# An eight-core mixture, state-space, attention and expert block: a new order of work, zero products in TensorE's gaps, and convolution weights spread by TensorE

### What is the reference?

```python
# x: (32 sequences, 128 positions, 128 features), float32
# 1. mixture: 8 experts (top 2 of a softmax gate) and a shared one, width 64 each
y = sum_k w_k * (leaky(x @ w_gate[e_k]) * (x @ w_up[e_k])) @ w_down[e_k] + shared(x)
# 2. state-space block on layernorm(y), 256 inner channels, 16 states
u, res = split(norm(y) @ in_proj_w.T)
u = silu(causal_conv(u, conv_w, 4 taps) + conv_b)
dt, B, C = split(u @ x_proj_w.T)                      # 8, 16, 16
delta = softplus(dt @ dt_proj_w.T + dt_proj_b)
h[t] = exp(delta[t] * A) * h[t-1] + delta[t] * B[t] * u[t]   # for each of the 16 states
x = x + y + ((C[t] . h[t] + u * D) * silu(res)) @ out_proj_w.T
# 3. attention: 16 heads of 64, one shared key and value, causal + key mask + bias + a null key
a = layernorm(softmax(q @ k.T / 8 + bias) @ v @ Wo)
# 4. experts: 15 of width 128 (top 3 of a softmax gate) and a shared one, relu
x = x + sum_e cw[e] * (relu(a @ eW1[e] + eb1[e]) @ eW2[e] + eb2[e]) + relu(a @ sW1 + sb1) @ sW2 + sb2
```

### What was edited?

- All five orders and all banks are new. Group 0 now goes through mix and pre ahead of most of the mixture of groups 1 and 2; the last attention and the experts of group 0 stand in another place too.
- A number after `~` in TensorE's order asks for that many products of zeros ahead of the item, 101 in all at 20 places: bfloat16, 128 rows, 256 columns, into the bank that the item will overwrite. They wait only for the zeros and for that bank.
- conv_w comes as one row of 4 KB. TensorE multiplies a row of ones by it into two banks, and VectorE multiplies in_proj_w by these, in place of the DMA to 128 partitions (512 KB) and of GpSimd's product.
- The small weights lose two parts: dt_proj (now 9 rows) and three bias rows (now one row that a DMA spreads). The mask comes to two partitions in place of 128; GpSimd zeroes the rest ahead of it.

```diff
-mix.lg/0:2 mix.mB/0:3,4 mix.wB/0:5 mix.mA/0:6,7 mix.lg/1:2 mix.mC/2:3,4 mix.mC/1:5,6 mix.mA/1:7,2 mix.mB/1:3,4
-mix.wA/1:5 mix.wB/1:6 mix.wA/0:3 mix.lg/2:7 mix.moe/1:2 mix.mC/0:5,4 mix.mA/2:6,3 mix.moe/0:5 mix.xnT/1:4
-mix.mB/2:7,6 pre.u/1:2 mix.xnT/0:3 mix.wA/2:4 pre.u/0:7 pre.r/0:6 scan.skip/1:5 pre.bc/0:3 scan.skip/0:4 pre.bct/1:2
-pre.d/0:7 pre.bct/0:5 mix.wB/2:3 pre.bw/0:4 mix.moe/2:6 pre.bc/1:2 pre.r/1:5 pre.d/1:3 mix.xnT/2:7 scan.t0/0:4
-pre.u/2:2 pre.r/2:6 scan.t1/0:7 scan.t2/0:4 scan.t3/0:7 scan.t4/0:4 scan.t5/0:7 scan.t6/0:3 pre.bct/2:6 scan.t7/0:2
...
-ffn.xfT/2:1 ffn.y13/1:4 ffn.eb/1:2 ffn.y14/1:6 ffn.y15/1 ffn.lg/2:0 ffn.z0/2:3 ffn.z1/2:7 ffn.z2/2:1 ffn.z3/2:5
-ffn.z4/2:4 ffn.z5/2:6 ffn.z6/2:0 ffn.y0/2:2 ffn.y1/2:3 ffn.z7/2:7 ffn.z8/2:1 ffn.y2/2:5 ffn.y3/2:4 ffn.y4/2:6
-ffn.y5/2:2 ffn.z9/2:0 ffn.z10/2:7 ffn.cwT/2:3 ffn.y6/2:1 ffn.y7/2:5 ffn.y8/2:4 ffn.y9/2:0 ffn.y10/2:6 ffn.z11/2:7
-ffn.z12/2:3 ffn.z13/2:2 ffn.z14/2:1 ffn.y11/2:5 ffn.y12/2:4 ffn.z15/2:7 ffn.eb/2:3 ffn.y13/2:0 ffn.y14/2:2 ffn.y15/2
+mix.lg/0:2~7 mix.mA/0:3,4~5 mix.wB/0:5 mix.mB/0:6,7 mix.mC/0:2,3 mix.wA/0:6 set.cv0/0:7 set.cv1/0:2 mix.moe/0:3
+mix.lg/2:5 mix.lg/1:4 mix.mA/1:6,7 mix.xnT/0:2 mix.mC/1:5,3 pre.r/0:6 pre.u/0:2 mix.mB/1:7,4 pre.bct/0:6 pre.bc/0:2
+mix.wB/1:5 pre.d/0:7 mix.wA/1:2 pre.bw/0:6 mix.mC/2:4,5 mix.moe/1:3 mix.mB/2:7,2 scan.t0/0:6 scan.skip/0:4
+mix.mA/2:5,7 mix.xnT/1:3 scan.t1/0:2 scan.t2/0:5 scan.t3/0:4 pre.u/1:3 scan.t4/0:6 scan.t5/0:2 mix.wB/2:5
+scan.t6/0:4 scan.t7/0:6 mix.wA/2:5 pre.bc/1:2 scan.t8/0:3 scan.t9/0:7 pre.bct/1:4 pre.d/1:6 scan.t10/0:5
+scan.t11/0:2 mix.moe/2:3 scan.t12/0:7 scan.t13/0:5 scan.t14/0:2 scan.skip/1:4 scan.t15/0:6~3 scan.gT/0:7~11
+mix.xnT/2:5 scan.op/0:2~3 scan.t0/1:6 scan.t1/1:3~2 pre.u/2:7 pre.r/2:5 scan.t2/1:2 scan.t3/1:4 pre.r/1:6
+scan.t4/1:3 scan.t5/1:2 scan.t6/1:4 pre.bc/2:3~2 scan.t7/1:6 scan.t8/1:5 scan.t9/1:2 scan.t10/1:7~13 prj.xT/0:4
+pre.d/2:6 prj.k/0:3 prj.q0/0:5 scan.skip/2:4 scan.t11/1:2~4 prj.v/0:7 prj.q1/0:4 scan.t12/1:5 scan.t13/1:4~7
...
+ffn.y7/2:4 ffn.z9/2:1 ffn.z10/2:0 ffn.z11/2:3 ffn.y8/2:5 ffn.z12/2:6 ffn.y9/2:2 ffn.y10/2:1 ffn.z13/2:0 ffn.y11/2:4
+ffn.z14/2:3 ffn.y12/2:5 ffn.z15/2:6 ffn.y13/2:2 ffn.eb/2:1 ffn.y14/2:0 ffn.y15/2
 """,
...
-mix.exp/0 mix.mB/0 set.aneg/0 mix.mA/0 mix.mC/2 mix.exp/1 mix.mC/1 set.mask/0 mix.mB/1 mix.mA/1 set.bias/0 mix.mC/0
-mix.y/1 mix.norm/1 mix.exp/2 mix.mA/2 mix.xnT/1 mix.mB/2 mix.y/0 mix.norm/0 mix.xnT/0 pre.su/1 pre.su/0 scan.skip/1
-pre.bc/0 scan.skip/0 pre.r/0 pre.ab/0 pre.sp/0 pre.bw/0 scan.a0/0 mix.y/2 pre.bc/1 mix.norm/2 scan.a1/0 scan.a2/0
...
+mix.exp/0 mix.mA/0 mix.mB/0 mix.mC/0 mix.y/0 mix.norm/0 mix.mA/1 mix.xnT/0 mix.exp/2 mix.exp/1 pre.r/0 pre.su/0
+mix.mC/1 set.bias/0 mix.mB/1 pre.bc/0 set.aneg/0 pre.ab/0 pre.sp/0 pre.bw/0 mix.mC/2 scan.a0/0 scan.a1/0 scan.a2/0
+scan.a3/0 mix.y/1 mix.norm/1 mix.mB/2 scan.a4/0 mix.mA/2 scan.skip/0 mix.xnT/1 scan.a5/0 scan.a6/0 scan.a7/0
...
-set.zero/0 mix.lg/0 mix.pick/0 mix.mB/0 mix.wB/0 mix.mA/0 mix.lg/1 mix.mC/2 mix.pick/1 mix.mC/1 set.null/0 mix.mA/1
-mix.wA/1 mix.mB/1 mix.wB/1 mix.wA/0 mix.st/1 mix.mv/1 mix.mC/0 mix.lg/2 mix.xn/1 mix.st/0 mix.mA/2 mix.pick/2
-mix.mB/2 mix.mv/0 mix.xn/0 mix.wA/2 pre.bct/1 pre.bct/0 mix.wB/2 pre.de/0 pre.du/0 mix.st/2 mix.mv/2 scan.h0/0
-mix.xn/2 scan.h1/0 scan.h2/0 scan.h3/0 scan.h4/0 scan.r0/0 scan.h5/0 scan.r1/0 scan.r2/0 scan.r3/0 pre.de/1
...
+set.zero/0 mix.lg/0 mix.pick/0 mix.mB/0 mix.mC/0 mix.wB/0 mix.mA/0 mix.wA/0 set.cv0/0 set.cv1/0 mix.st/0 mix.mv/0
+mix.lg/2 mix.xn/0 mix.mA/1 mix.lg/1 mix.pick/2 mix.pick/1 set.null/0 pre.bct/0 mix.mB/1 mix.wB/1 mix.mC/1 pre.de/0
+mix.wA/1 pre.du/0 mix.mC/2 scan.h0/0 scan.h1/0 mix.st/1 mix.mv/1 scan.h2/0 mix.xn/1 mix.mB/2 scan.h3/0 scan.h4/0
+scan.r0/0 scan.h5/0 scan.h6/0 scan.r1/0 scan.h7/0 scan.h8/0 scan.r2/0 scan.r3/0 scan.h9/0 scan.r4/0 mix.wB/2
...
-set.diag/0 set.conv/0 set.bias/0 mix.xy/1 mix.xy/0 scan.b0/0 scan.b1/0 scan.b2/0 scan.b3/0 scan.b4/0 scan.b5/0
-scan.b6/0 mix.xy/2 scan.b7/0 scan.b8/0 scan.b9/0 scan.b10/0 scan.b11/0 scan.b12/0 scan.b13/0 scan.b14/0 scan.b15/0
-scan.b0/1 scan.b1/1 scan.b2/1 scan.b3/1 scan.b4/1 scan.b5/1 scan.b6/1 scan.b7/1 scan.b8/1 scan.b9/1 scan.b10/1
...
+set.diag/0 scan.b0/0 scan.b1/0 scan.b2/0 scan.b3/0 scan.b4/0 scan.b5/0 mix.xy/0 scan.b6/0 scan.b7/0 scan.b8/0
+scan.b9/0 scan.b10/0 scan.b11/0 scan.b12/0 scan.b13/0 scan.b14/0 scan.b15/0 scan.b0/1 scan.b1/1 scan.b2/1 scan.b3/1
+scan.b4/1 scan.b5/1 scan.b6/1 scan.b7/1 scan.b8/1 scan.b9/1 scan.b10/1 set.bias/0 scan.b11/1 mix.xy/1 scan.b12/1
+scan.b13/1 scan.b14/1 scan.b15/1 scan.b0/2 scan.b1/2 scan.b2/2 scan.b3/2 scan.b4/2 scan.b5/2 scan.b6/2 scan.b7/2
...
+def dummies():
+
+    counts = {}
+    for token in ORDER["PE"].split():
+        name, _, count = token.partition("~")
+        if count:
+            name, _, rest = name.partition("/")
+            counts[int(rest.partition(":")[0]), *name.split(".")] = int(count)
+    return counts
...
-         "null_v": 1, "xp": DI * ONE_ROW, "xpt": DI * (NS + B_FIRST), "r_w": ED, "dtw": DI * P, "rows": DH + NH + ED}
+         "null_v": 1, "xp": DI * ONE_ROW, "xpt": DI * (NS + B_FIRST), "r_w": ED}
...
+        dtw = sb("dtw", [DT_ROW + DTR + 1, DI * P])
+        dtw_t = dtw[DT_ROW:, :].rearrange("p (h m) -> p h m", h=DI)
+        rows = sb("rows", [P, DH + NH + ED])
+        null_rows, router_b = rows[:, 0:DH + NH], rows[:, DH + NH:]
+        conv_row = sb("conv_row", [1, TAPS * DI * P])
+        ones = sb("ones", [1, P])
...
-        conv_w = chain[:, 0:2].rearrange("p c n -> p (c n)").rearrange("p (k h m) -> p k h m", k=TAPS, h=DI)
...
+            "conv_w": (conv_row[:], A["conv_w"]),
-            "conv_w": (chain[:, 0:2].rearrange("p c n -> p (c n)"), A["conv_w"].to_broadcast([P, TAPS * DI * P])),
+            "dtw": (dtw[DT_ROW:, :], A["dtw"]),
-            "mask": (mask_u8[:], A["mask"].to_broadcast([P, NB * P])),
+            "rows": (rows[:], A["rows"].to_broadcast([P, DH + NH + ED])),
+            "mask0": (mask_u8[0:1, :], A["mask"]),
+            "mask1": (mask_u8[64:65, :], A["mask"]),
...
+                    if name[:4] == "mask":
+                        sp.wait_ge(consts, MASK)
...
-                if item == "conv":
-                    pool.wait_ge(loaded["in"], 16)
-                    pool.wait_ge(loaded["conv_w"], 16)
-                    pool.tensor_tensor(conv_t[:], conv_w, in_t[:, 0].unsqueeze(1).to_broadcast([P, TAPS, DI, P]),
-                                       ALU.mult).then_inc(*pool_set.done("conv"))
-                elif item == "diag":
...
+                elif item[:2] == "cv":
+                    i = int(item[2])
+                    dve.wait_ge(*pe_set.at(item))
+                    dve.wait_ge(loaded["in"], 16)
+                    dve.tensor_tensor(conv_t[:, 2 * i:2 * i + 2], in_t[:, 0].unsqueeze(1).to_broadcast([P, 2, DI, P]),
+                                      psum(0, "set", item)[:].rearrange("p (k h m) -> p k h m", k=2, h=DI),
+                                      ALU.mult).then_inc(*dve_set.done(item))
...
+                if item[:2] == "cv":
+                    i = int(item[2])
+                    pe.wait_ge(loaded["conv_w"], 16)
+                    pe.wait_ge(*dve_set.at("ones"))
+                    o = take(g, "set", item)
+                    product(o[:], ones[:], conv_row[:, i * 4 * P:(i + 1) * 4 * P]).then_inc(*pe_set.done(item))
+                    return
...
-                    pe.wait_ge(*pool_set.at("conv"))
+                    pe.wait_ge(*dve_set.at("cv0"))
+                    pe.wait_ge(*dve_set.at("cv1"))
...
+            def stay_awake(count, g, stage, item):
+                pe.wait_ge(*dve_set.at("zero_col"))
+                o = take(g, stage, uses_of(stage, item)[0])
+                for _ in range(count):
+                    pe.matmul(o[:, 0:2 * P], zero_col[:].to_broadcast([P, P]), zero_col[:].to_broadcast([P, 2 * P]),
+                              start=True, stop=True)
+
             todo = {"set": setup, "mix": mix, "pre": pre, "scan": scan, "prj": prj, "att": att, "ffn": ffn}
+            idle = dummies()
             for g, stage, item, _ in orders["PE"]:
+                if (g, stage, item) in idle:
+                    stay_awake(idle[g, stage, item], g, stage, item)
                 todo[stage](item, g)
```

More of the change, by code:

```diff
@@ L54 @@
[L54 to L68, removed]
@@ new lines @@
+pre.d/2:6 prj.k/0:3 prj.q0/0:5 scan.skip/2:4 scan.t11/1:2~4 prj.v/0:7 prj.q1/0:4 scan.t12/1:5 scan.t13/1:4~7
+scan.t14/1:2~7 prj.q2/0:5 prj.q3/0:3 scan.t15/1:4~2 att.S0/0:6,2 pre.bct/2:5 scan.gT/1:3 att.S1/0:4,7 scan.op/1:3
+scan.t0/2:6 scan.t1/2:2~8 scan.t2/2:3~2 prj.xT/1:5~9 prj.v/1:4~6 prj.k/1:7 prj.q0/1:5 scan.t3/2:6 prj.q1/1:4
+scan.t4/2:2 scan.t5/2:7 att.t0/0:5 att.t1/0:3 prj.q2/1:4 prj.q3/1:5 scan.t6/2:6 att.S0/1:2,4 att.t2/0:7 att.t3/0:3
+scan.t7/2:5 att.o0/0:6 scan.t8/2:7 scan.t9/2:2 att.o1/0:3 att.S1/1:5,7 att.S0/2:4,2 scan.t10/2:5 scan.t11/2:6
@@ new lines @@
```

(56 more changed lines are left out.)

61 lines of the change are left out of this document (28 added, 33 removed).

### What did one profiled run look like?

The page is one execution under the profiler, slowest core; times in us unless marked ns, Lnnn a source line. Parts: engine busy times, 40 slices in busy tenths (PEclk is TensorE's granted clock), DMA queues, the critical chain, the costliest instruction groups (busy, mean ns, idle before and its releaser), DMA issues.

```text
span 204.1 us, 3893 instructions; the slowest of 8 cores (199.2 to 204.1 us)
## 1 busy us (share of the span) xinstructions
PE 166.7 (82%) x1070; PEld 133.7 (66%) x1070; DVE 140.8 (69%) x495; ACT 130.5 (64%) x406; POOL 67.5 (33%) x86
## 2 busy tenths in 40 slices
...
DMA packets 5652, 11.58 MB, mean 57 GB/s; under 512 B 688, under 2 KB 2304, under 8 KB 5248
## 3 DMA queue, kind: packets, MB, share of 16 engines
...
## 4 chain that ended last, share of the span: by engine, by line
PE 50%; issue 17%; POOL 12%; ACT 9%; DVE 6%; DMA 3%; SPq 0%; POOLq 0%; DVEq 0%; ACTq 0%
PE bank L1041 26%; POOL chain L569 10%; ACT sc L735 5%; PE bank L1221 4%; PE bank L1231 4%; DMA w_gu<-in_gu 3%; PE bank L1240 3%; PE bank L1106 3%; PE bank L1167 2%; PE bank L1089 2%; PE bank L1212 2%; DVE sc L967 2%; DVE chain L919 1%; ACT bank L693 1%; DVE x_n L1005 1%
## 5 line engine op out<-in xcount | busy, mean ns | idle before, releaser
L569 POOL TENSOR_TENSOR chain<-du,rows_w 128x256 f32<-128x256 f32 (+1 forms) x48 | 42.7, 912 | 53.3 <-PE bank L1167 40.0
L919 DVE TENSOR_TENSOR_SCAN chain<-bank,chain 128x256 f32<-128x256 f32 (+1 forms) x48 | 39.7, 855 | 4.3 <-ACT bank L693 4.1
L693 ACT ACTIVATE bank<-delta,small 128x127 f32<-128x127 f32 (+1 forms) x96 | 33.7, 393 | 2.8 <-DVE chain L919 2.5
L1167 PE MATMUL bank<-ident,chain 128*128 128x128 f32 x128 | 26.1, 335 | 9.5 <-DVE chain L919 7.9
L930 DVE SCALAR_TENSOR_TENSOR acc<-bank,bct,acc 128x256 f32<-128x256 f32 x64 | 28.4, 472 | 5.1 <-PE bank L1167 3.3
L1167 PEld LDWEIGHTS bank<-ident,chain 128*128 128x128 f32 x128 | 17.1, 168 | 16.7 <-DVE chain L919 12.9
L577 POOL TENSOR_TENSOR sc<-sc,den 128x512 f32<-128x512 f32 x16 | 16.5, 1040 | 34.5 <-DVE den L974 34.5
L735 ACT ACTIVATE sc<-sc,neg_max 128x129 f32<-128x129 f32 x64 | 24.8, 391 | 2.4 <-DVE neg_max L967 2.3
L1005 DVE SCALAR_TENSOR_TENSOR x_n<-bank,cw_ffn,x_n 128x128 f32<-128x128 f32 x60 | 18.9, 347 | 7.7 <-PE bank L1041 4.6
L781 ACT ACTIVATE fh<-bank,small 128x128 f32<-128x128 f32 (+1 forms) x48 | 16.5, 403 | 7.4 <-PE bank L1041 7.2
L1041 PE MATMUL bank<-xf_t,f_w 128*128 128x128 f32 (+1 forms) x96 | 19.2, 333 | 2.1 <-ACT fh L781 1.1
...
## 6 DMA issues: line engine op xcount, KB each, us to landing
...
```

The source lines that it names most:

```text
L569: pool.tensor_tensor(place, du[:, at], rows_w[:, at, s, :].unsqueeze(2).to_broadcast([P, n, DI, P]), ALU.mult).then_inc(*pool_scan.done(it ...
L693: ins = act.activation(wide[:, :, h, 1:], delta[:, at, h, 1:], ACT.Exp, scale=a_neg[:, h, s:s + 1])
L919: dve.tensor_tensor_scan(slot(s, g), bank[s % DECAYS][:, 0:n * DI * P], slot(s, g), 0.0, ALU.mult, ALU.add).then_inc(*dve_scan.done(item, g))
L1167: ins = pe.transpose(seq(o, j), seq(slot(s, g), j), ident[:])
```

### How long did it take before?

| | us |
|---|---|
| device time, median of 3 runs (lowest to highest) | 207.35 (206.12 to 207.57) |
| device time of the profiled execution | 205.92 |
| its span, slowest core (2) | 204.1 |
| spans of its eight cores | 199.2 to 204.1 |
| mean granted TensorE clock, by core | 0.883 to 0.911 |
| busy in the span: TensorE, VectorE, ScalarE, GpSimd | 166.7, 140.8, 130.5, 67.5 |

### Faster or slower?

The edit saved 10.5% of the run time.

| | before | after |
|---|---|---|
| device time, us: median (lowest to highest), 4 runs each | 206.74 (205.55 to 207.57) | 184.96 (183.05 to 185.63) |
| ratio, 95% interval | | 0.8949 (0.8852 to 0.9046) |
| profiled span, slowest core | 204.1 | 183.4 |

The account below looks back on a forecast made before the run. It took preparation to bound the kernel until 46 us, VectorE from 46 to 120 us and TensorE from 160 us. 207.35 less 7 (start), 3 (clock) and 2 (after 160 us) gave about 195.5 us, range 188 to 204.

Parts of the forecast that it names:

- The step on the start: Preparation before the scan, 25 to 46 us: a third of TensorE's 21 us, 7 us, moves behind the scan's start.
- The step that VectorE's idle time in the scan shrinks little: Between 46 and 160 us: VectorE's 20 us of idle time shrinks little; no gain counted.
- a gain of 2 us: After 160 us: the new order may take 2 us of the 5.2 us that TensorE idles there.
- The step on the clock: Scan, 46 to 120 us: zero products hold TensorE's clock, but VectorE bounds the stretch, so only 3 us gained.
- The 2.47 us of TensorE on the chain: Before the scan: read as one double-width weighting of groups 1 and 2, which group 0 no longer waits behind.
- The first input of the scan: End of the preparation: the scan's first inputs were read as appearing at 46.6 us.
- the 55.4 us of TensorE work: Scan, 46 to 120 us: TensorE's busy time at granted clocks 0.62 and 0.83, put at about 42 at full clock.
- The step that the convolution weights were not waited for: Before the scan: GpSimd's product, finished by 16 us, did not hold up the scan; replacing it gains nearly nothing.
- The rival of the forecast: Scan: deferred mixture lands on VectorE, zeros delay transposes, tail starts no earlier: 210 us; slower by over 1% given 0.06.

### Why the kernel became faster, and why by more than was forecast

**The measured outcome.** The kernel went from 206.74 to 184.96 us (ratio 0.8949), 21.8 us, where 12 us (195.5 us, range 188 to 204) were forecast. The direction was right, and so was the idea that an earlier start of group 0 carries the most. Two steps failed: the gain at the start was put at half its size, and the idle time of VectorE behind the start was taken to stay nearly as it was.

**The main cause is the new order of work on all engines, with its banks.** With the new loads and convolution weights but the old orders and no zeros the kernel took 206.2 us against 207.2 for before (0.9967, 0.9858 to 1.0075, no difference). With the new orders and zeros but the old loads it took 183.11 us (0.8859). With the new orders and loads and no zeros it took 186.47 us (0.8991). The order does two things, and both are measured.

*It starts the recurrence early.* Group 0 goes through mixture and preparation first, and most of the mixture of groups 1 and 2 moves between the scan steps. The recurrence starts at 34.1 us in place of 47.1 (slowest cores; the medians of the eight cores are 32.2 and 47.1). With the old order put back up to the start of the scan, and the new one kept behind it, the recurrence started at 50.1 us (median 47.6) and the kernel took 199.69 us, 14.7 us over the changed kernel. The deferred mixture hardly cost anything: the stretch from the first to the last step of the recurrence was 87.7 us with it inside and 85.5 us without, and the medians of the eight cores are 86.0 and 86.1.

*It keeps VectorE full during the recurrence.* VectorE idled 16.6 us between the first and last step before (107.6 us, 91.05 busy) and 5.2 us after (87.7 us, 82.54 busy). Part of this is paid back: the weighted sums of group 0's experts left that stretch, and the tail behind the last step grew from 49.4 to 61.6 us. TensorE is busy 58.17 us of these 61.6. Scan and tail together gained 7.7 us. The kernel with the old start and the new rest has this gain and no other: its recurrence starts as late as before, and it is 7.5 us faster than before.

**The step on the start was mis-sized: 7 us forecast, 13.0 us measured in the traces (14.9 by the medians of the eight cores), 14.7 us in the run with the old start.** A third of the 21 us between 25 and 46 us was assumed to move behind the start. TensorE began 255 products ahead of the first step before and 178 after, 12 of these products of zeros: of the real ones 89 moved, about a third as well. But it is a third of all that TensorE did ahead of the first step, 39.92 us, and not of 21: its real products there took 39.92 us before and about 28.7 after (31.67 less 2.9 for the zeros), 11.2 us less. And the forecast left out TensorE's waits, which fell from 7.2 to 2.4 us; the new order asks first for the pair of expert weights that lands first, and its first product of the mixture began at 4.9 us in place of 7.7. On the core compared, a lower clock in this stretch (0.85 against 0.97) took some of this back.

**The step that VectorE's idle time in the scan shrinks little was wrong.** It was put at 20 us between 46 and 160 us and left out of the sum. Between the first and last step of the recurrence it fell by 11.4 us (16.6 to 5.2). The forecast also gave the tail a gain of 2 us, where it lost 12.2, as work moved from the scan into it. The net for scan and tail was 5 us forecast, for the clock and the tail, and 7.7 measured: the two misses cancel in part, so a net this near is luck.

**The step on the clock: 3 us forecast, 1.5 us measured in the new order and 3.7 us in the old one.** The reasoning held: VectorE bounds that stretch, so a higher clock of TensorE gains little. Putting 100 products of zeros into the old order raised the granted clock between 46 and 100 us from 0.66 to 0.94 and took 203.58 us against 207.27 (0.9838, 0.9728 to 0.9947; 1.1 to 5.6 us). By the medians of the eight cores the first step came no earlier (47.3 against 47.1), the stretch of the recurrence was 2.7 us shorter (102.8 against 105.5), and VectorE idled 12.1 us in it against 14.7. Taking the zeros out of the new order lowered the clock of the scan stretch only from 0.94 to 0.85; TensorE began 238 real products there between 46 and 100 us, and 200 in the kernel before, so the deferred work fills some of the gaps. The time rose by 1.5 us, a difference whose intervals overlap.

The Trainium skill, page "TensorE: Matmul & The Clock Gate", section "What's actually happening", says that "the default state is throttled, and activity releases the throttle". By that rule products of zeros count as activity, and the trace agrees, with the 0.66 that became 0.94.

**Three readings of the prediction were off, and the sum does not hang on them.** The 2.47 us of TensorE on the chain were the mixture's last product of group 1 (20 products with `w_down`), not a weighting; it is work of a later group all the same. The first input of the scan was begun at 46.0 us, not 46.6. And the 55.4 us of TensorE work, were all of it to scale with the granted clocks, would be 39 us at full clock (33.58 x 0.62 + 21.85 x 0.83), not 42.

**The step that the convolution weights were not waited for was right.** GpSimd's product of them was done by 16 us, and undoing all changes of the loads cost nothing (183.11 us against 184.96, intervals overlapping).

**The rival of the forecast did not come.** It was that the deferred mixture lands on VectorE inside the scan and the kernel ends at 210 us. A form of it can be built: with the new order only up to the first scan item, and the leftover mixture of groups 1 and 2 right behind it, the inputs of the scan were ready at 38.7 us, the first step still came at 52.9 us, and the kernel took 209.16 us. The real change has the same mixture between the steps.

**What stays open.** The old start with the new rest gained 3.8% on before, the new order up to the end of group 0's scan with the old rest 2.7% (1.9% with the preparation of group 2 moved some steps later), and both together 10.5%. About 4% thus appeared only with both halves, so the 14.7 us of the early start are its worth with the new rest behind it; with the old rest the same early start (first step at 33.8 us) gained 5.6 us. In the kernels with the old rest and an early start, VectorE idled 22.6 and 22.3 us during the recurrence against 16.6 before: the early start was in good part turned into waiting. Whether that is the old order's own, or comes of two orders joined by hand at one place, was not settled. Nor were the new banks tried with the old sequence, so sequence and banks are not told apart.
